# A recommender tower's last step: layer two split by inputs round the last Gram tile

### Which function is being tuned?

```python
e = jnp.stack([tbl_0[ids[:, 0]], tbl_1[ids[:, 1]],
...
               tbl_25[ids[:, 25]]], axis=1)                 # (2048, 26, 128)
sd = jnp.einsum('bfd,bd->bf', sparse_values, dense_features)
ss = jnp.einsum('bfd,bgd->bfg', sparse_values, sparse_values)
iu, ju = jnp.triu_indices(F, k=1)
pairs = ss[:, iu, ju]
z = jnp.concatenate([dense_features, sd, pairs], axis=1)
h = jnp.concatenate([z, r_dense_features], axis=1)
h = jnp.maximum(h @ W_top1 + b_top1, 0.0)                    # 607 -> 512
h = jnp.maximum(h @ W_top2 + b_top2, 0.0)                    # 512 -> 256
y = h @ W_top3                                               # 256 -> 1
```

### Which lines change?

Layer two of step 6 is computed by inputs: hidden chunks 2 and 3 for both outputs before the last Gram tile, chunks 0 and 1 behind the dense chunk of step 7's layer one. Its results lie in the second half of the two banks of `ps_g[0]`. The last Gram tile is copied one bank at a time, the first when half of the products are done. The dense chunk of step 7 is split as soon as the first half of layer two is done. ScalarE splits the pair chunks of step 7 ahead of the copy of step 6's y. SyncE stores every y; ScalarE did before. The new semaphores are `s_gramhalf` and `s_h2half`.

```diff
@@ -229,6 +231,8 @@
             return ps_g[0][:, n % 2, n // 2 * SB:(n // 2 + 1) * SB]
 
         def h2_out(i, n):
+            if i == NS - 2:
+                return ps_g[0][:, n, SB:2 * SB]
             return ps_g[n if i == NS - 1 else 0][:, 0, n * SB:(n + 1) * SB]
 
         y_out = ps_g[0][0:1, 1, 0:SB]
@@ -266,6 +270,13 @@
                             ps_g[t][32 * q:32 * q + F, :, 0:GROUPS * F].rearrange("v b (g c) -> v c b g", c=F))
             last.then_inc(done, 1)
 
+
+        def copy_last_gram(copy, quarters, half):
+            t, at = (NT - 1) % TS, slice(half * GROUPS, (half + 1) * GROUPS)
+            for q in quarters:
+                last = copy(gram[64 * t:64 * t + F, :, q * JJ:(q + 1) * JJ][:, :, at],
+                            ps_g[t][32 * q:32 * q + F, half, 0:GROUPS * F].rearrange("v (g c) -> v c g", c=F))
+            return last
 
         block = ctx.enter_context(nc.Block())
 
@@ -293,6 +304,11 @@
             sp.dma_start(b2s[:], b2).then_inc(s_w, 16)
             sp.dma_start(w3s[:], w3).then_inc(s_w, 16)
 
+            def store_y(i):
+                sp.wait_ge(s_ycopy, i + 1)
+                sp.dma_start(out.rearrange("(q n j) o -> o n q j", q=Q, n=NT)[:, TS * i:TS * (i + 1)],
+                             y.rearrange("o (t q j) -> o t q j", t=TS, q=Q)).then_inc(s_out, 16)
+
             def move_pairs(n, chunks):
                 for b in BLOCKS:
                     if b[2] in chunks:
@@ -303,6 +319,8 @@
                     load_dense(i + 1)
                 sp.wait_ge(s_gact, TS * i + 1)
                 sp.wait_ge(s_gdve, TS * i + 1)
+                if i >= 2:
+                    store_y(i - 2)
                 if i >= 1:
                     sp.wait_ge(s_h1, i * H1C)
                 move_pairs(TS * i, (1, 2))
@@ -310,7 +328,9 @@
                     sp.wait_ge(s_gact, TS * i + 2)
                     sp.wait_ge(s_gdve, TS * i + 2)
                     move_pairs(TS * i + 1, (1, 2))
-                if i >= 1:
+                if i == NS - 1:
+                    sp.wait_ge(s_h2half, 1)
+                elif i >= 1:
                     sp.wait_ge(s_h2, i * N2 // P)
                 move_pairs(TS * i, (0,))
                 if i + 1 < NS:
@@ -319,6 +339,8 @@
             sp.wait_ge(s_gdve, NT)
             for b in BY_SP:
                 sp.dma_start(*pair_views(NT - 1, b)).then_inc(s_zsp[b[2]], 16)
+            store_y(NS - 2)
+            store_y(NS - 1)
             sp.wait_ge(s_out, 16 * NS)
 
         @block.gpsimd
@@ -340,7 +362,7 @@
                             out=row_buffer(n, k)[:, slot, :], out_offset=None, in_=tables[f],
                             in_offset=bass.IndirectOffsetOnAxis(ap=ids_all[:, n, f:f + 1], axis=0),
                         ).then_inc(s_gathx if k == NB else s_gath[n % TS][k], 16)
-            pool.wait_ge(s_h2, (NS - 1) * N2 // P)
+            pool.wait_ge(s_h2half, 1)
             pool.wait_ge(s_gact, NT)
             pool.wait_ge(s_gdve, NT)
             for b in BY_POOL:
@@ -417,6 +439,8 @@
                         last = nc.tensor.matmul(
                             ps_g[n % TS][32 * q:32 * q + F, g // GROUPS, (g % GROUPS) * F:(g % GROUPS + 1) * F],
                             at[:, s, 1:V], at[:, s, 0:F], start=True, stop=True)
+                if n == NT - 1 and part == NG // 2 - 1:
+                    last.then_inc(s_gramhalf, 1)
                 if part == NG - 1:
                     last.then_inc(s_gram, 1)
 
@@ -470,6 +494,22 @@
                                                 start=(c == 0 and w is w2_hi and x is zh_hi),
                                                 stop=(c == H1C - 1 and w is w2_lo))
                 last.then_inc(s_h2, 1)
+
+            def layer_two_inputs(half):
+
+                i = NS - 2
+                if half == 0:
+                    pe.wait_ge(s_h1lo, (i + 1) * H1C)
+                for n in range(N2 // P):
+                    for c in ((2, 3), (0, 1))[half]:
+                        for w, x in ((w2_hi, zh_hi), (w2_hi, zh_lo), (w2_lo, zh_hi)):
+                            last = nc.tensor.matmul(h2_out(i, n), w[:, c, n * P:(n + 1) * P], x[:, H1AT[c], :],
+                                                    start=(c == 2 and w is w2_hi and x is zh_hi),
+                                                    stop=(c == 1 and w is w2_lo))
+                    if half == 1:
+                        last.then_inc(s_h2, 1)
+                if half == 0:
+                    last.then_inc(s_h2half, 1)
 
             def layer_three(i):
                 pe.wait_ge(s_h2act, (i + 1) * N2 // P)
@@ -566,11 +606,11 @@
             for i in range(NS):
                 first_half(i)
                 second_half(i)
-            layer_two(NS - 2, 0)
+            layer_two_inputs(0)
             for part in range(NG):
                 gram_products(NT - 1, part)
-            layer_two(NS - 2, 1)
             layer_one_last(ZORDER[0])
+            layer_two_inputs(1)
             layer_three(NS - 2)
             for c in ZORDER[1:]:
                 layer_one_last(c)
@@ -644,12 +684,9 @@
                 if i >= 1:
                     act.wait_ge(s_out, 16 * i)
                 nc.scalar.copy(y, y_out).then_inc(s_ycopy, 1)
-                act.wait_ge(s_ycopy, i + 1)
-                act.dma_start(out.rearrange("(q n j) o -> o n q j", q=Q, n=NT)[:, TS * i:TS * (i + 1)],
-                              y.rearrange("o (t q j) -> o t q j", t=TS, q=Q)).then_inc(s_out, 16)
 
             def split_dense(i):
-                if i >= 1:
+                if 1 <= i < NS - 1:
                     act.wait_ge(s_h2, i * N2 // P)
                 nc.scalar.copy(zh_hi[:, 0, :], dense_t[:, i % 2]).then_inc(s_zhi, 1)
 
@@ -771,15 +808,21 @@
                     split_w2(1)
                 relu_one(i - 1, (2, 3))
                 copy_item("rows", b, 3)
-            gram_out(NT - 1)
+            act.wait_ge(s_h2half, 1)
+            split_dense(NS - 1)
+            act.wait_ge(s_gramhalf, 1)
+            for c in range(NZ):
+                act.wait_ge(s_z[c], (NS - 1) * ZMOVED[c])
+            copy_last_gram(nc.scalar.copy, (0, 1), 0)
+            act.wait_ge(s_gram, NT)
+            copy_last_gram(nc.scalar.copy, (0, 1), 1).then_inc(s_gact, 1)
             act.wait_ge(s_gdve, NT)
             act.wait_ge(s_gact, NT)
             for b in BY_ACT:
                 act.dma_start(*pair_views(NT - 1, b)).then_inc(s_zact[b[2]], 16)
-            split_dense(NS - 1)
             relu_two(NS - 2)
+            split_z(NS - 1)
             copy_y(NS - 2)
-            split_z(NS - 1)
             relu_one(NS - 1, (0, 1, 2, 3))
             relu_two(NS - 1)
             copy_y(NS - 1)
@@ -832,6 +875,9 @@
             def split_z(i):
                 dve.wait_ge(s_zhi, i * ZC + 1)
                 nc.vector.tensor_sub(zh_lo[:, 0, :], dense_t[:, i % 2], zh_hi[:, 0, :].bitcast(fp32)).then_inc(s_zlo, 1)
+                split_pairs(i)
+
+            def split_pairs(i):
                 for m, c in enumerate(ZORDER[1:]):
                     dve.wait_ge(s_zhi, i * ZC + m + 2)
                     nc.vector.tensor_sub(zh_lo[0:ZR[c - 1], c, :], z[0:ZR[c - 1], c, :],
@@ -900,8 +946,15 @@
                 if i == 1:
                     split_w2(1)
                 relu_one(i - 1, (2, 3))
-            gram_out(NT - 1)
-            split_z(NS - 1)
+            dve.wait_ge(s_zhi, (NS - 1) * ZC + 1)
+            nc.vector.tensor_sub(zh_lo[:, 0, :], dense_t[:, (NS - 1) % 2], zh_hi[:, 0, :].bitcast(fp32)).then_inc(s_zlo, 1)
+            dve.wait_ge(s_gramhalf, 1)
+            for c in range(NZ):
+                dve.wait_ge(s_z[c], (NS - 1) * ZMOVED[c])
+            copy_last_gram(nc.vector.tensor_copy, (2, 3), 0)
+            dve.wait_ge(s_gram, NT)
+            copy_last_gram(nc.vector.tensor_copy, (2, 3), 1).then_inc(s_gdve, 1)
+            split_pairs(NS - 1)
             relu_one(NS - 1, (0, 1, 2, 3))
```

More of the change, by code:

```diff
@@ L204, in build @@
         s_gram = sem("s_gram")
+        s_gramhalf = sem("s_gramhalf")
         s_gact = sem("s_gact")
@@ L216, in build @@
         s_h2 = sem("s_h2")
+        s_h2half = sem("s_h2half")
         s_h2act = sem("s_h2act")
```

### What did one profiled run look like?

One profiled execution on the slowest core, in us unless ns is written; L12 is line 12 of the kernel. 1 busy time (PEld: TensorE's weight loads), 2 busy tenths in 40 slices (PEclk: granted clock), 3 DMA queues, 4 the chain that ended last, 5 costly groups with the idle time before them and its releaser, 6 DMA issues.

```text
span 394.4 us, 13853 instructions
## 1 busy us (share of the span) xinstructions
PE 345.5 (88%) x6238; PEld 313.5 (79%) x6238; DVE 251.8 (64%) x269; ACT 195.6 (50%) x301; POOL 260.9 (66%) x274
## 2 busy tenths in 40 slices
PE   0859888669999999999999999999999999949576
PEld 0848777559998898989997898889897898838465
DVE  2977987638757865868658864878568864731211
ACT  3566344727446454544455553735454643764212
POOL 5788777777777777777777777777777777500100
PEclk9988999959999999999999999999999999998969
DMA  8993243342223222232223222232223222200100
GB/s 208 241 233 103 51 118 80 92 111 57 61 61 74 73 55 70 64 86 50 68 58 89 63 57 65 67 79 55 70 57 92 56 58 62 66 11 5 29 13 0
DMA packets 21718, 29.65 MB, mean 75 GB/s; under 512 B 6752, under 2 KB 15486, under 8 KB 21660
## 3 DMA queue, kind: packets, MB, share of 16 engines
q0 software_dynamic: 8544, 17.36, 17.7%
q1 hardware_dynamic: 11657, 9.52, 10.2%
q10 hardware_dynamic: 1459, 1.89, 1.7%
HBM read 25.60 MB, written 0.01 MB: 65 GB/s over the span
## 4 chain that ended last, share of the span: by engine, by line
PE 72%; POOL 15%; issue 7%; DVE 2%; ACT 1%; DMA 1%; ACTq 1%
PE ps_t L381 16%; PE ps_t L382 14%; POOL rows L339 13%; PE ps_g L417 11%; PE ps_g L436 11%; PE ps_t L394 7%; PE ps_g L469 6%; PE ps_g L477 2%; POOL h L339 2%; PE ps_t L449 2%; PE ps_id L358 2%; DVE onehot L805 2%; DMA ids_all<-in_ids 1%; DMA rows<-in_tbl,ids_all 1%; DVE gram L265 1%
## 5 line engine op out<-in xcount | busy, mean ns | idle before, releaser
L339 POOL DMA_INDIRECT rows<-in_tbl,ids_all x256 | 250.8, 980 | 79.7 <-issue 77.1
L805 DVE TENSOR_TENSOR onehot<-ps_id,entry_f 125x1024 fp32r<-125x1024 f32 x152 | 179.3, 1219 | 59.6 <-PE ps_t L382 37.9
L381 PE MATMUL ps_t<-onehot,tab_hi 125*128 125x256 f32 x608 | 161.7, 299 | 11.2 <-DVE onehot L805 11.0
L382 PE MATMUL ps_t<-onehot,tab_lo 125*128 125x256 f32 x608 | 155.1, 288 | 0.2 <-issue 0.2
L381 PEld LDWEIGHTS ps_t<-onehot,tab_hi 125*128 125x128 f32 x608 | 119.2, 196 | 19.8 <-issue 12.4
L382 PEld LDWEIGHTS ps_t<-onehot,tab_lo 125*128 125x128 f32 x608 | 119.5, 197 | 1.7
L595 ACT COPY vec<-ps_t 128x512 f32<-128x512 f32 (+1 forms) x84 | 81.1, 1017 | 42.4 <-PE ps_t L394 38.7
L417 PE MATMUL ps_g<-vec 128*26 128x26 f32 x4096 | 54.8, 192 | 8.5 <-issue 5.5
L417 PEld LDWEIGHTS ps_g<-vec 128*26 128x26 f32 x4096 | 44.8, 103 | 20.3 <-issue 11.5
L265 ACT COPY gram<-ps_g 26x832 f32<-26x832 f32 x32 | 27.0, 843 | 52.2 <-PE ps_g L417 52.0
L394 PE MATMUL ps_t<-ident,rows 128*128 128x128 f32 x256 | 41.9, 288 | 11.5 <-DMA rows<-in_tbl,ids_all 11.5
(11 more groups left out here) (64 smaller groups left out, 265.0 us busy)
## 6 DMA issues: line engine op xcount, KB each, us to landing
rows<-in_tbl,ids_all POOLq DMA_INDIRECT x256
gram<-in_tbl SPq DMA_DIRECT2D x6, 448.0 KB
vec<-in_tbl SPq DMA_DIRECT2D x4, 448.0 KB
wraw<-in_W_top ACTq DMA_DIRECT2D x7, 256.0 KB, 3.1
zh_lo<-gram SPq DMA_DIRECT2D x32, 36.0 KB
rows_d<-in_r_dense_features SPq DMA_DIRECT2D x32, 32.0 KB
zh_lo<-gram SPq DMA_DIRECT2D x16, 31.5 KB
zh_lo<-gram SPq DMA_DIRECT2D x15, 28.0 KB
```

The lines of the kernel that those rows point to most:

```text
L339: pool.indirect_dma_start(out=row_buffer(n, k)[:, slot, :], out_offset=None, in_=tables[f], in_offset=bass.IndirectOffsetOnAxis(ap=ids_all ...
L381: nc.tensor.matmul(o, tab_hi[0:PK, x, b, :], onehot[0:PK, part, k, :], start=(b == 0), stop=False)
L382: last = nc.tensor.matmul(o, tab_lo[0:PK, x, b, :], onehot[0:PK, part, k, :], start=False, stop=(b == NK - 1))
L805: last = nc.vector.tensor_tensor(onehot[0:PK, part], ps_id[0:PK, x % 2:x % 2 + 1, :].broadcast_to((PK, HK, SB)), entry_f[0:PK, part * HK:( ...
```

### What were the times without the change?

| what | value |
|---|---|
| time, median of 3 | 396.41 us (395.42 to 398.25) |
| the profiled execution, its time | 396.28 us |
| the same execution, its span | 394.4 us |
| TensorE matmul busy | 345.5 us, 88% |
| VectorE busy | 251.8 us, 64% |
| ScalarE busy | 195.6 us, 50% |
| GpSimd busy | 260.9 us, 66% |
| mean granted TensorE clock | 0.965 of full speed |

### Did it help?

New time over old: 0.9865, so faster.

| | kernel before | changed kernel |
|---|---|---|
| time, median of 4 | 396.63 us (395.42 to 398.25) | 389.40 us (388.81 to 390.40) |
| ratio of the times | | 0.9865, 95% interval 0.9816 to 0.9913 |
| the profiled execution, its time and span | 396.28 us, 394.4 us | 389.17 us, 387.5 us |
| mean granted TensorE clock | 0.965 | 0.977 |
| TensorE matmul busy | 345.5 us | 342.4 us |

The account below looks back on a forecast made before the run. The prediction took the chain of waits in the tail as the bound: pair chunks starting at 374.8 us in place of 380.89, 6.1 us less, with clock losses perhaps shrinking up to 1.5 us. It gave 390.1 us, between 388.2 and 392.3 us.

Parts of the forecast that it names:

- an earlier start of the pair chunks: Last layer one: the remaining chunks start on TensorE at 374.8 us in place of 380.89, 6.1 us less.
- up to 1.5 us from the clock: TensorE: clock losses may shrink by up to 1.5 us, or a semaphore handoff costs some tenths.
- The copies were to end about 1.0 us earlier: Last Gram tile: one bank copied under the second half of the products, copies ending at 370.4 us.
- SyncE was to issue the last pair moves as soon as the copies were done: Tail: SyncE is free when the copies end and issues until about 372.9 us.
- Layer three was to be followed at once by the first pair chunk: Behind step 6's layer three: first pair chunk is split by then, so layer one goes on at 374.8 us.
- ScalarE's issues were to end at 372.3 us and ReLU at 373.2 us: ScalarE behind the last Gram copies: two issues of pair moves, then ReLU of step 6.
- The pairs were to be in by 374.8 us: Last pair moves: SyncE issues until about 372.9 us, the last landing takes 1.9 us as before.
- Layer three was put at 1.5 us: Step 6 on TensorE: layer three takes 1.5 us, to 374.8 us.
- The way to no gain: SyncE's y store, 0.7 us, delays chunks in six earlier steps; landings stay near 377 us; 4.2 us return, 395.5 us.
- only the tail moves: Only the last Gram tile, then layers one to three of the last two steps, change; the rest stays.

Follow-up runs that it names:

- a second set of runs: The changed kernel unaltered, run again beside the kernel before: 390.45 us against 394.55 us, ratio 0.9865; its profile is the changed kernel's second one.
- both later sets of runs: Four kernels undoing a part or altering the kernel before, beside it at 394.2 us; changed kernel again and with tile copied whole, beside it at 394.55 us.
- all eight profiles: One profiled execution each of before, changed, changed again, layer two by outputs, y first, tile copied whole, before with pairs first, before filled; medians 389.40 to 396.63 us.
- the three kernels where ScalarE stores y: Kernel before, 396.63 us; with the pair split ahead of the copy of y, 391.83 us; with TensorE's waits filled, 392.12 us.
- the five where SyncE does: Changed kernel, 389.40 us, and again, 390.45 us; changed with layer two by outputs, 392.16 us; y copied first, 391.73 us; tile copied whole, 391.28 us.
- the three that undo one part of the change each: Changed kernel with layer two by outputs, 392.16 us; with y copied ahead of the pair split, 391.73 us; with the last Gram tile copied whole, 391.28 us.

### Why was the prediction right in its time, and which steps missed?

The forecast was 390.1 us, 6.1 us from an earlier start of the pair chunks and up to 1.5 us from the clock; measured were 389.40 us against 396.63 us, a ratio of 0.9865 (0.9816 to 0.9913), and in a second set of runs 390.45 us against 394.55 us, 0.9865 again (0.9802 to 0.9927). The time came in close partly by luck. The kernel before had a median near 394.5 us in both later sets of runs, and from there a gain of 6.3 us, which the forecast amounts to, ends near 388 us; the ratio stands for 5.4 us.

**The main cause.** Most of TensorE's waiting in the last 30 us is gone: 3.4 us ahead of the dense chunk of step 7's layer one and 2.2 us behind layer three of step 6 before, 1.1 us ahead of layer three after. Counted from the first matmul of layer two of step 6, the three pair chunks of the last layer one start after 11.0 us in place of 17.2, and, with the clock at 1.00 in place of 0.72, take 4.49 us in place of 6.05. That is 6.1 and 1.6 us; the final store gives back 0.15 us, and 7.5 us are left. Two parts of the change carry it, about equally. Putting only the pair split ahead of the copy of y into the kernel before shortened this stretch by 4.1 us, 3.4 us of them behind the place where that edit acts. Taking only the split of layer two by inputs out of the changed kernel, with the early dense split that hangs on it, lengthened it by 3.9 us (3.2 us against the changed kernel's second profile).

**What left the chain, in the 6.1 us.**

| piece of the chain | before, us | after, us |
|---|---|---|
| layer two's first half and the Gram products | 5.6 | 5.3 |
| copies of the last Gram tile behind its products | 2.1 | 1.2 |
| ScalarE's two issues of pair moves | 1.9 | 2.5 |
| dense split, after that ReLU of step 6 in its place | 1.05 | 1.0 |
| dense chunk of layer one | 2.8 | 0 |
| layer three of step 6 | 1.55 | 1.0 |
| copy and store of y, split of the first pair chunk | 2.2 | 0 |

**Steps that held.** The copies were to end about 1.0 us earlier: relative to the end of the products it was 0.87 us. SyncE was to issue the last pair moves as soon as the copies were done: it began at 370.89 us in place of 372.72. Layer three was to be followed at once by the first pair chunk: it was. The start of the pair chunks was to come 6.1 us earlier: 5.5 us on the span's clock, 6.1 us from the start of layer two, which came 0.6 us later.

**Steps that missed.** ScalarE's issues were to end at 372.3 us and ReLU at 373.2 us. They ended at 373.4 and 374.3: they began 0.4 us later than forecast, and from the first issue to the last end it was 2.52 us in place of 1.84. Issue on ScalarE and SyncE now begins within 0.04 us of each other, and the first of ScalarE's took 1.68 us in place of 0.98; that the one is the cause of the other is not shown. The Trainium skill, "DMA: Bandwidth & Descriptors", section "Issuing engines are not separate DMA queues", says that issuing from several engines at once saves only the sequencers' time of starting a transfer; here even that wasn't saved in full, as ScalarE's two issues took 0.7 us longer beside SyncE's. The pairs were to be in by 374.8 us; ScalarE waited for the second chunk's until 375.51 us, 0.7 us late and still in time for TensorE. Layer three was put at 1.5 us, its length at the low clock of before, and took 1.02. The two errors, 1.1 us late and 0.5 us short, are why 374.8 became 375.39.

**Sums that don't close.** 6.1 us off 396.4 us is 390.3 us, not 390.1. The way to no gain was priced at 4.2 us, which would end at 394.3 us; for the 395.5 us that were given no further term is named.

**The term that was treated too lightly is the clock.** It stood as a side remark of up to 1.5 us. In the tail of the kernel before it was 0.59 over the dense chunk, 0.64 over layer three and 0.72 over the pair chunks, between the levels of 1.2 GHz (0.50) and 2.4 GHz (1.00). With TensorE's waits filled by matmuls whose results nothing uses, and all else of the kernel before kept, the clock was 1.00 throughout and the three took 1.44, 0.97 and 4.57 us in place of 2.78, 1.55 and 6.05, 3.4 us less. This overlaps with the 7.5 us and is no share to be added to the others, since the dense chunk has left the chain altogether. The Trainium skill, "TensorE: Matmul & The Clock Gate", section "What's actually happening", says that the throttled state is the default and that recent activity releases it; the trace of this run agrees, since activity alone kept the clock at 1.00 where the waits had let it fall to 0.59. The total held because errors offset each other: what the clock gave in layer three paid for most of ScalarE's longer issue, and the 1.6 us that it gave in the pair chunks, which the sum of 390.1 us left out, stood against a tail that began 0.6 us later and a kernel before that was 0.2 us slower.

**What the bank-by-bank copy is worth depends on the rest.** It was counted as 1.0 us. With the tile copied whole in the changed kernel, TensorE's wait ahead of layer three was 1.75 us, the clock fell to 0.50 over layer three, and the stretch was 27.5 us long, against 23.2 and 23.8 us in the two profiles of the changed kernel. That is the trace of one execution, the slowest of its four, and the times don't resolve it (391.28 us against 390.45 us in the same set of runs). With layer two by outputs, and the pair split ahead of the copy of y, the copy by banks together with SyncE's store shortened nothing: 27.0 us with the two, 26.6 us without.

**The strongest way to no gain did not happen as described, but the steps ahead of the tail were not left alone.** SyncE's store of y ahead of the pair moves in each step was to cost up to 4.2 us. The store issued in the last step of the loop ran from 354.63 us for 0.72 us, and SyncE's next pair moves began at 363.11 us, held by layer one, so it delayed none of them. Still, the forecast's "only the tail moves" doesn't hold in the traces. SyncE's pair moves of step 1, ahead of any store of y, begin like this in the kernel before and the changed one:

```profile
104.79 23.32 SPq L299 DMA_DIRECT2D zh_lo<-gram  x16
...
104.25 23.29 SPq L315 DMA_DIRECT2D zh_lo<-gram  x16
```

From there to the first matmul of the tail it is 258.9 us before and 260.1 us after. In all eight profiles it is 258.6 to 258.9 us in the three kernels where ScalarE stores y, and 260.0 to 260.9 us in the five where SyncE does: 1.7 us between the means, with no overlap, and the store is the only edit that acts there. This fits a ratio that stands for 5.4 us beside a tail that is 7.5 us shorter. By what path the store would cost this is not known, and with one execution of each kernel the cause is not shown.

What stays open: the store of y by SyncE was not tried alone, and by the traces it is the part of the change that may have cost time. In the tail it matters little: the stretch from layer two of step 7 to the end is 7.62 and 7.66 us in the two profiles of the changed kernel and 7.46 us in the kernel before.

### What carries over to other kernels?

Read a tail by the start and the length of each piece after every wait of TensorE: the length says what the wait cost in clock, and that can equal the wait itself. Look for work that waits only because of a buffer or an engine's program order (here the dense chunk and the split of the pairs), move it into a wait, and let results that only leave the chip go last on an engine that feeds TensorE. Once single times scatter as much as the effects do, compare stretches that start at one fixed instruction, also those that the change should leave alone, and count for an edit only what lies behind the place where it acts.

### What did the runs show of the hardware?

- Short waits were enough for the low clock. In the changed kernel with the copy of step 6's y put back ahead of the pair split, TensorE waited 1.2 us behind layer three, with the clock at 1.00 before, and the 6.06 us behind it ran at a mean of 0.72; without that wait, 4.51 us at 1.00. Not every wait does it: both kernels wait 1.0 us ahead of layer three, and there the clock stays at 1.00.
- Equal work ahead of the tail varies by the clock too. The same 24 matmuls of step 6's layer one, at about 354 us, took 4.48, 4.61 and 4.90 us in the three kernels where ScalarE stores y, and 5.10 and 5.46 us in the two profiles of the changed kernel, 5.13, 5.46 and 4.41 us in the three that undo one part of the change each. Whether the store has a part in this is open.
- ScalarE's first issue of a pair move took 1.68 to 1.69 us in the four profiles where SyncE's began 0.04 to 0.05 us later, 1.49 us where SyncE's began 0.37 us later, and 0.98 us in the three where a SyncE issue was already under way and the next began 0.33 to 0.34 us later. ScalarE's second took 0.81 to 0.84 us in all eight, beside issues of SyncE, and SyncE's own beside them took 0.77 to 0.83 us. So it isn't the overlap alone; what it is stays open.
- Half a copy is more than half as long: 26 rows of 416 numbers took ScalarE 0.50 us against 0.85 us for 832. The split copy cost 2.0 us of ScalarE in place of 1.7, but half of it ran under the products, and the copies ended 0.87 us sooner behind them.
